# A recommendation tower on one core: one-hots paced one gather later, the last tile's matmuls in another order, and matmuls on the identity left out

## What was changed

`s_pace` is raised one gather later. The matmuls of `stay_warm` are left out: 16 (32 records) before the third tile's first transposes and 6 (12 records) before the third tile's `layer1`; the four at the start of the kernel stay. Around the last tile, half of the third tile's `layer1` (chunks 2 and 3) moves behind the early products, and the relus of these chunks move in between the copies of the last tile; the last transposes move ahead of all of the last tile's `layer1`, whose early steps now follow the second products for all four chunks. Chunk 2 of the last tile is written to a bank of the transposes.

```
-PACE_FROM, PACE = 1, 2
+PACE_FROM, PACE = 2, 2
...
-WARM_SECOND, WARM_THIRD = 16, 6
+WARM_SECOND, WARM_THIRD = 0, 0
...
         def chunk(t, c):
-            return hid[:, (t + c) % 2, c // 2, :]
+            return tp[:, 1, 0, :] if (t, c) == (LAST, 2) else hid[:, (t + c) % 2, c // 2, :]
...
-            relus(2, range(C1))
-            z_copies(act, copy, LAST, (0, 1), s_main_a, s_za, [partial(xt_block, act, copy, LAST, 3)])
+            relus(2, (0, 1))
+            z_copies(act, copy, LAST, (0, 1), s_main_a, s_za, [partial(relus, 2, (2, 3)), partial(xt_block, act, copy, LAST, 3)])
...
-                                     start=j == 0 and (t < LAST or c < 2), stop=j == STEPS - 1, skip_group_check=True)
+                                     start=j == 0 and (t < LAST or c < 3), stop=j == STEPS - 1, skip_group_check=True)
...
             ready_for_layer1(2)
-            chunks(2, (0, 1))
+            chunks(2, (0,))
             transposes(3, 2)
-            chunks(2, (2, 3))
+            chunks(2, (1,))
             ready_for_products(LAST, range(EARLY_BLOCKS))
             products(LAST, range(COUPLES), 1, LATE_COLS).then_inc(s_gram, 1)
+            chunks(2, (2, 3))
             transposes(LAST, 3)
             layer2_all(2)
+            transposes(LAST, 4)
             blocks_in_xt(LAST, (3,))
             bias2(LAST)
-            ready_for_layer1(LAST)
-            layer1(LAST, 0, range(EARLY))
-            transposes(LAST, 4)
-            pe.wait_ge(s_y, LAST)
-            layer1(LAST, 1, range(EARLY))
+            z_done(TILES)
             blocks_in_xt(LAST, (4,))
             products(LAST, range(COUPLES), *whole).then_inc(s_gram, 1)
-            for c in (2, 3):
+            ready_for_layer1(LAST)
+            pe.wait_ge(s_y, LAST)
+            for c in range(C1):
                 layer1(LAST, c, range(EARLY))
             z_done(TILES + 1)
             for c in range(C1):
-                if c >= 2:
-                    pe.wait_ge(s_h1, C1 * LAST + c - 1)
+                if c == C1 - 1:
+                    pe.wait_ge(s_h1, C1 * LAST + 2)
                 layer1(LAST, c, range(EARLY, STEPS))
```

## The computation

```
e = stack([tbl_f[ids[:, f]] for f in range(26)], axis=1)    # 512 x 26 x 128
combined = concatenate([e, dense[:, None, :]], axis=1)      # 512 x 27 x 128
interact = einsum('bfd,bgd->bfg', combined, combined)
z = interact[:, TRIU_I, TRIU_J]                             # 351 pairs
h = concatenate([z, dense], axis=1)                         # 479
h = maximum(h @ W_top1 + b_top1, 0)                         # 512
h = maximum(h @ W_top2 + b_top2, 0)                         # 256
y = h @ W_top3
```

## The kernel as it stood

| what | value |
|---|---|
| time, median of 3 runs | 113.76 us (113.51 to 113.99) |
| profiled execution | 112.97 us, span 111.2 us |
| mean granted TensorE clock | 1.000 |
| TensorE matmul busy | 101.1 us (91%) |
| TensorE weight load busy | 85.3 us (77%) |
| ScalarE busy | 76.7 us (69%) |
| GpSimd busy | 70.7 us (64%) |
| VectorE busy | 66.8 us (60%) |
| chain that ended last | GpSimd 49%, issue 21%, TensorE 19%, the rest 11% |

### One profiled run, no edit

How to read it: one execution, slowest core, us unless ns; L and a number is a source line. 1 busy time by engine, 2 the same in 40 slices (tenths; PEclk the granted TensorE clock), 3 DMA queues, 4 the chain that set the end, 5 groups by cost and what they waited for, 6 DMA issues and landing times.

```text
span 111.2 us, 2790 instructions
## 1 busy us (share of the span) xinstructions
PE 101.1 (91%) x1095; PEld 85.3 (77%) x1095; DVE 66.8 (60%) x157; ACT 76.7 (69%) x175; POOL 70.7 (64%) x80
## 2 busy tenths in 40 slices
PE   4968999999999999999969989979969999799891
PEld 4626756878768888799869977969858999499780
DVE  2398999999999994225952984120696204900601
ACT  5399679999989969996998892219994214720650
POOL 3777777777777777777767777777767777000000
DMA  2999989999422121122122221122211222000000
GB/s 46 367 383 399 389 285 198 153 328 337 120 72 52 43 55 47 47 60 62 49 52 49 69 55 47 47 55 69 53 47 47 58 65 52 24 0 6 0 6 1
DMA packets 6497, 11.93 MB, mean 107 GB/s; under 512 B 2694, under 2 KB 3462, under 8 KB 6484
## 3 DMA queue, kind: packets, MB, share of 16 engines
q1 hardware_dynamic: 4163, 7.01, 20.9%
q0 software_dynamic: 2304, 4.72, 16.1%
q10 hardware_dynamic: 16, 0.02, 0.1%
HBM read 11.74 MB, written 0.00 MB: 106 GB/s over the span
## 4 chain that ended last, share of the span: by engine, by line
POOL 49%; issue 21%; PE 19%; ACT 3%; DMA 3%; DVE 2%; POOLq 1%; DVEq 0%
POOL rows L343 48%; PE hid L567 8%; PE gram L558 7%; DMA rows<-tbl,idx 3%; ACT zt L351 3%; DVE zt L260 2%; PE tp L577 2%; PE tp L542 1%; PE hid L583 1%; ACT xt L351 1%; POOLq L337 0%; DVE h L483 0%; POOL ident L323 0%; POOL ident L321 0%; POOLq L342 0%
## 5 line engine op out<-in xcount | busy, mean ns | idle before, releaser
L343 POOL DMA_INDIRECT rows<-tbl,idx x72 | 69.8, 970 | 22.9 <-issue 21.7
L530 PE MATMUL hid<-hot,part 128*128 128x512 f32 x128 | 34.9, 428 | 1.3 <-DVE hot L455 1.3
L530 PEld LDWEIGHTS hid<-hot,part 128*128 128x128 f32 x128 | 25.5, 205 | 8.0 <-ACT part L351 1.4
L455 DVE TENSOR_TENSOR hot<-gram,row_no 128x1536 fp32r<-128x1536 f32 x16 | 28.0, 1750 | 2.8 <-PE gram L514 2.2
L351 ACT ACTIVATE zt<-gram 5x96 f32<-5x96 f32 (+8 forms) x80 | 18.3, 229 | 10.0 <-PE gram L558 9.0
L558 PE MATMUL gram<-xt 128*64 128x52 f32 (+1 forms) x640 | 19.9, 223 | 1.3 <-ACT zt L351 1.0
L567 PE MATMUL hid<-zt,w_sb 128*128 128x128 f32 x160 | 19.9, 278 | 1.1 <-DVE zt L260 0.6
L558 PEld LDWEIGHTS gram<-xt 128*64 128x64 f32 x640 | 19.2, 138 | 2.3 <-ACT zt L351 1.3
L567 PEld LDWEIGHTS hid<-zt,w_sb 128*128 128x128 f32 x160 | 18.7, 192 | 2.1 <-ACT zt L351 1.9
L252 DVE COPY zt<-gram 14x96 f32<-14x96 f32 (+3 forms) x32 | 8.2, 257 | 14.5 <-PE gram L558 14.1
L414 ACT ACTIVATE h<-hid,b_sb 128x128 f32<-128x128 f32 x16 | 5.8, 367 | 12.1 <-PE hid L567 11.9
(11 more groups left out here) (35 smaller groups left out, 48.9 us busy)
## 6 DMA issues: line engine op xcount, KB each, us to landing
tbl<-picked_tables SPq DMA_DIRECT2D x8, 512.0 KB, 8.4
w_sb<-w SPq DMA_DIRECT2D x5, 256.0 KB
rows<-tbl,idx POOLq DMA_INDIRECT x72, 2.6
w_sb<-w SPq DMA_DIRECT2D x1, 512.0 KB, 16.3
found<-x_p SPq DMA_DIRECT2D x1, 256.0 KB, 6.5
zt<-dot SPq DMA_DIRECT2D x16, 0.1 KB
w_sb<-w SPq DMA_DIRECT2D x1, 128.0 KB, 10.7
b_sb<-b SPq DMA_DIRECT2D x1, 128.0 KB, 12.5
```

What stands on the lines that cost most here:

```text
L343: pool.indirect_dma_start(rows[:, t % 2, row_of(p), :], None, tables[f][:, :], bass.IndirectOffsetOnAxis(ap=idx[:, t, f:f + 1], axis=0),). ...
L455: dve.tensor_tensor(hot[:, k % 2, c:c + ROWS_ONCE, :], dve_ids(k).rearrange("p (o n) -> p o n", o=1).to_broadcast([P, ROWS_ONCE, B]), row_ ...
L530: last = pe.matmul(lookup_bank(k), part[:, i, n, c, :], hot[:, i, c, :], start=n == 0 and c == 0, stop=n == 1 and c == ROWS_EACH - 1)
```

## Timing with the edit

Change in run time: +0.69%.

The changed kernel takes 114.40 us (median of 20 runs, 113.51 to 116.57), the kernel before, in the same measurement, 113.51 us (median of 20): a ratio of 1.0069, 95% interval 1.0048 to 1.0091. It is 0.7% slower. The mean granted clock was 0.953 to 0.985 in the 20 runs. The profiled execution took 113.86 us, its span is 112.1 us. A ratio leaves out runs more than 1.5% above a kernel's fastest; where TensorE's clock falls in some runs and not in others, the runs left out are partly those with the most falls, so medians of all runs stand beside the ratios.

What follows compares the result with a forecast made beforehand. TensorE was fed by one-hot lookups to about 46 us, then serial gathers to 94 us, then a chain behind the last set the end. Sum: 113.8 + 0.6 + 1.7 - 0.3 - 0.6 + 0.75 = 116.0 us, range 113.0 to 118.2.

Steps and rivals of the forecast that it cites:

- the pace: First lookups: one gather later makes them 1.3 us late, of which 0.6 us is lost at the end.
- the identity matmuls: Before the third tile's transposes and `layer1`: leaving them out loses 1.7 us by a slower clock and gains at most 0.3 us.
- the order: Last tile: last products start 0.6 us earlier, but early records behind them take 0.75 us more.
- 0.6 us won, for six `layer1` records: Last tile: six matmul records leave the place before the last transposes, so the last products start some 0.6 us earlier.
- 0.75 us lost by the early `layer1` records: Behind the last products: 24 early records, 2.9 us, replace 12 records of 1.60 us and 0.55 us of idle.
- the last gather set the end: From 46 to 94 us serial gathers set when rows arrive; a chain behind the last one sets the end.
- the idle at 51 to 56 us: Where 32 identity records go: about 4.8 us idle may halve the clock, up to 3.9 us, six chances in ten.
- the twelve records at 82 us: Identity records before a wait for `zt`: leaving them out gives at most 0.3 us.
- The strongest way to the other side: Clock holds, shifted one-hots no longer stretch single gathers by 0.6 us, lookups' delay is absorbed: 112.6 us; faster 0.17.

## Afterwards

### Why the prediction was right in direction and wrong in size

The forecast was 116.0 us, 2% slower, in a range of 113.0 to 118.2; it came out 114.4 us, 0.7% slower. Measured one by one, the new pace alone costs 0.75% (0.85 us), the new order of the last tile alone gains 1.2% (1.4 us), and leaving the identity matmuls out of a kernel that has the new pace and the new order costs 1.0% (1.15 us). Pace and order multiply to 1.0075 x 0.9877 = 0.9951; the kernel that has both and keeps the identity matmuls measured 0.9967 (0.9936 to 0.9998). The main cause of the slower time is TensorE's clock, which falls where those matmuls had kept the engine busy; together with the late first gather it outweighs what the order gains. With the identity matmuls put back the changed kernel took 112.87 us and was faster than the kernel before.

The prediction had the pace at 0.6 us, the identity matmuls at 1.7 - 0.3 = 1.4 us and the order at 0.75 - 0.6 = 0.15 us, all three lost. The first two are near what was measured. The order is nearly all of the miss: 0.15 us lost was forecast and 1.4 us gained was measured, a difference of 1.55 us, where forecast and time are 1.6 us apart.

**The order: the term that failed.** The prediction set 0.6 us won, for six `layer1` records that no longer stand ahead of the last transposes, against 0.75 us lost by the early `layer1` records that now follow the last products. The loss is about right: from the start of the last products to the last `layer2` the kernel before took 8.16 us and the kernel with the new order alone 8.71 us, 0.55 us more. The gain was far too small: from the start of the last gather to the last products it is 98.80 - 93.44 = 5.36 us before and 97.89 - 93.97 = 3.92 us with the new order alone, 1.44 us less.

The sum had no term for the half of the third tile's `layer1` (20 records) that moves behind the early products. The early products start 93.44 - 89.07 = 4.37 us ahead of the last gather before and 93.97 - 88.15 = 5.82 us ahead of it with the new order alone, 1.45 us earlier. From the early products to the last ones the same time passes, 9.73 us before and 9.74 us with the new order alone, although the 20 records (2.50 us) now stand there. They stand in the place of twelve early records of the last tile (0.94 and 0.83 us), of which the prediction priced six, and of idle in which TensorE waited for copies to `xt` and `zt` (0.41 and 0.32 us; 0.15 us is left), which it did not price.

Nor did the last gather set the end before, as the prediction had it. In the kernel before, the last transposes began 4.07 us after the last gather; with the new order alone they began 2.54 us after it, and its rows had landed at 2.4 us. So TensorE came late to rows that were, by estimate from these numbers, there for some 1.5 us, and that was there to be won. Behind the last gather the traces account for 1.44 - 0.55 = 0.89 us of the gain, the low end of what the interval of the times allows (0.8 to 2.0 us). The moves within the new order were not timed apart.

**The clock: the mechanism was right, the place was not.** The prediction priced the idle at 51 to 56 us, where 32 records on the identity are gone, at up to 3.9 us with six chances in ten, 1.7 us after slack, and counted the twelve records at 82 us as a gain of at most 0.3 us. In the profiled execution the clock fell in both places. The first fall is the longer one, 6.24 us for products that take 3.94, and the traces show no cost of it at the end. The third tile's products start at 75.66 us and the last gather at 94.34 us in the changed kernel; with only the 32 records put back it is 75.66 and 94.33 us, with all of them put back 75.50 and 94.18 us. Without the fall TensorE waits for gathered rows instead, 0.93 and 0.65 us with all of them put back.

The second fall, behind 2.50 us of idle, stands where no such slack is left: two chunks and the transposes between them run at a mean granted clock of 0.62, the early products start at 89.39 us instead of 88.34 us with all put back, and the last `layer2` follows at 107.84 instead of 106.80 us. With only the 32 records put back the kernel still took 113.87 us, 1.0 us more than with all of them by the medians of all runs and 0.5 us more by the ratios, which leave out the longest runs. The remaining 0.3 to 0.6% up to the changed kernel is not placed by any trace, so that the second place has the whole cost is not shown. The twelve records took 1.50 us and held nothing up, since the chunks behind them waited for the copies to `zt` anyway (they start at 84.75 us with the records and at 84.92 us without). That they are worth having is shown by the medians and by the 1.05 us at the early products in the traces; the intervals of the two ratios (1.0012 and 0.9967) overlap.

The Trainium skill's page "TensorE: Matmul & The Clock Gate", in its section "HAM oscillation — how this bites in real kernels", tells of waits for DMA between bursts of matmuls that throttle the array again, so that the next burst starts cold. The trace agrees, with a wait for copies to `zt` in place of one for DMA: the granted clock was 0.50 of the full one in the stretch from 55 to 60 us, and 1.00 in the same stretch with the identity matmuls back.

**The pace: nearly the right size for a wrong reason.** The prediction, and the description of the change ahead of it, took the new constant to raise `s_pace` one gather later, so that the lookups would be 1.3 us late and 0.6 us of it would reach the end. The code says otherwise: the offset is subtracted before the test for evenness, the first gather itself now passes it, and every raise comes one gather earlier. The one-hots did not come later: the second starts at 6.89 us in both kernels, right behind VectorE's own work, and the last at 40.51 us before and 40.30 us after. What costs is the extra raise between the wait for the ids and the first gather: that gather began at 3.52 us instead of 2.90 us, and all 72 gathers go one after another behind it. With the new pace alone and this one raise moved behind the first gather the ratio went from 1.0075 to 0.9981. So 0.6 us forecast against 0.85 us measured is luck. The times settle which instruction costs; how the 0.6 us carries through to the last gather is not shown by single profiles. The last gather begins at 93.44 to 94.00 us in the four with the early first gather and at 93.97 to 94.34 us in the four with the late one, and in each one to three gathers are stretched by about 0.6 us.

**The strongest way to the other side** was named as the clock holding, single gathers no longer stretched and the delay of the lookups absorbed, with 112.6 us. The clock held with the identity matmuls put back, and that kernel took 112.87 us; but two gathers were stretched there as before (1.55 and 1.54 us), and the reason for its gain was the order, which the prediction had not seen.

### What to carry to other kernels

Read the end of a kernel mark by mark (last arrival, its first use, the last products, the last stage), and ask at each mark whether TensorE waited for it or came late to it: here a gain and a loss that cancelled in the total stood apart that way, and the rows that had lain ready were where the order's gain came from. When a piece of work moves, price what it leaves as well as what it joins. Before work "without result" is taken off TensorE, ask what the engine would do instead: where it would only wait, the work costs little, and the clock behind the wait cost 0.5 to 1.0 us here where there was no slack. And what is put ahead of the first of a row of serial issues can delay the whole row.

### What the runs showed of the hardware

The granted clock fell behind an idle of 2.50 us in the changed kernel (a mean of 0.62 from 84.92 to 89.40 us) and stayed at 1.00 behind one of 2.52 us in an execution with the identity matmuls left out alone: the same gap does not always bring a fall, and runs of one kernel differ by it (113.14 to 116.08 us in twelve runs of that kernel, 113.42 to 114.86 us in ten runs of one whose clock stayed at 1.000).

One raise of a semaphore on GpSimd, between the wait for the ids and the first gather, put that gather off by 0.6 to 0.7 us (2.87 to 2.97 us in the four profiles without it, 3.52 to 3.61 us in the four with it), while raises between later gathers show no such cost: the idle between two gathers is 0.30 to 0.32 us with a raise or without.
